# Mixer of a state-space layer: a new order of TensorE's work in a slot, and step factors of two chunks first

**Trace summary.** How to read it: one execution, slowest core, us unless ns; L and a number is a source line. 1 busy time by engine, 2 the same in 40 slices (tenths; PEclk the granted TensorE clock), 3 DMA queues, 4 the chain that set the end, 5 groups by cost and what they waited for, 6 DMA issues and landing times. The chain is left out here.

```text
span 3673.3 us, 64981 instructions
## 1 busy us (share of the span) xinstructions
PE 3174.4 (86%) x17496; PEld 2602.3 (71%) x17496; DVE 2188.7 (60%) x6880; ACT 1133.6 (31%) x3219; POOL 1878.3 (51%) x2517
## 2 busy tenths in 40 slices
PE   8966616999999999999986988898299999999998
PEld 8962215767676767676665888887188888888887
DVE  1124467878777777778652666666255555555554
ACT  0003313444343434344334555554011111111111
POOL 1004333666565656556442677777635445535544
PEclk9985557999999999999997999999599999999999
DMA  7655510001010101000003333332334344433333
GB/s 254 238 180 159 149 33 13 26 24 27 24 26 23 26 23 26 23 26 26 25 20 78 93 94 94 92 95 74 101 66 70 63 72 77 71 59 65 65 62 46
DMA packets 215626, 257.98 MB, mean 70 GB/s; under 512 B 44626, under 2 KB 192115, under 8 KB 214323
## 3 DMA queue, kind: packets, MB, share of 16 engines
q1 hardware_dynamic: 114241, 113.95, 11.7%
q0 software_dynamic: 51200, 64.02, 10.7%
q10 hardware_dynamic: 49937, 77.23, 6.0%
HBM read 116.77 MB, written 140.41 MB: 70 GB/s over the span
## 5 line engine op out<-in xcount | busy, mean ns | idle before, releaser
L1729 POOL DMA_INDIRECT out_rows<-ex_ans,ex_token x256 | 398.7, 1557 | 498.5 <-DVE ex_ans L1821 387.3
L1775 ACT ACTIVATE ex_sil<-ex_bank 128x512 f32<-128x512 f32 x256 | 153.2, 598 | 873.3 <-PE ex_bank L1848 873.3
L1860 PE MATMUL ex_bank<-ex_w,ex_ht 128*128 128x192 f32 x2048 | 342.9, 326 | 0.0
L1860 PEld LDWEIGHTS ex_bank<-ex_w,ex_ht 128*128 128x128 f32 x2048 | 336.0, 190 | 4.9
L1794 DVE TENSOR_TENSOR ex_ht<-ex_sil,ex_bank 128x512 f32<-128x512 f32 x256 | 174.5, 684 | 206.4 <-ACT ex_sil L1775 206.4
L727 POOL TENSOR_TENSOR mx_rn<-mx_rs,mx_half 120x12 f32<-120x12 f32 x112 | 283.4, 2530 | 21.2 <-POOL mx_rs L724 21.2
L992 DVE SCALAR_TENSOR_TENSOR mx_cv<-mx_vb,mx_cw,mx_cv 128x120 f32<-128x120 f32 x1008 | 290.4, 341 | 0.9
L1362 POOL DMA_INDIRECT slots<-ff_z,ff_sidx x224 | 227.0, 1013 | 92.7 <-issue 75.5
L1576 PE MATMUL ff_bank<-ff_w,ff_gt 128*120 128x192 f32 x1344 | 226.7, 329 | 0.0
L1576 PEld LDWEIGHTS ff_bank<-ff_w,ff_gt 128*120 128x120 f32 x1344 | 220.7, 185 | 0.3 <-ACT ff_gt L1403 0.2
L1848 PE MATMUL ex_bank<-ex_zt_low_rest,ex_w_head 128*128 128x512 f32 x512 | 208.1, 406 | 7.5 <-issue 7.5
(11 more groups left out here) (251 smaller groups left out, 7643.4 us busy)
## 6 DMA issues: line engine op xcount, KB each, us to landing
slots<-tk_empty ACTq DMA_DIRECT2D x8, 4224.0 KB, 14.2
ex_z<-slots SPq DMA_DIRECT2D x64, 528.0 KB, 4.3
nm_h<-h_rows SPq DMA_DIRECT2D x28, 360.0 KB, 4.2
x_rows<-nm_x ACTq DMA_DIRECT2D x28, 360.0 KB, 4.8
x_t<-nm_xts ACTq DMA_DIRECT2D x28, 360.0 KB, 5.2
mx_xts<-x_t SPq DMA_DIRECT2D x112, 90.0 KB, 2.4
mx_xin<-x_rows SPq DMA_DIRECT2D x112, 90.0 KB, 1.9
x_rows<-mx_x ACTq DMA_DIRECT2D x112, 90.0 KB, 1.8
```

Of the source, the lines that this page charges most:

```text
L1729: eng.indirect_dma_start(out=out[:, :], out_offset=IndirectOffsetOnAxis(ap=token[:, p, j:j + 1], axis=0), in_=ans[:, p, j, :], in_offset=N ...
L1775: eng.activation(sil[:, f % 2, :], bank[2 + 2 * (f % 2)][:, :], ACT.Silu).then_inc(e["silu"], 1)
L1860: ins = eng.matmul(o, ht[:, p, f, 128 * j:128 * j + 128], w2[:, px, f, :], start=(f == 0), stop=(f == NH - 1))
```

**Timings so far.**

- Median of 3 runs: 3680.66 us (3675.89 to 3685.44)
- Profiled execution: 3675.12 us, its span 3673.3 us
- TensorE busy over the span: 3174.4 us (86%)
- VectorE, ScalarE, GpSimd busy: 60%, 31%, 51%

**Computes.**

```python
def _mixer(x, w_in, conv_w, w_bc, D_skip, w_out):
    gate, vraw, params = jnp.split(x @ w_in, [D_INNER, 2 * D_INNER], axis=-1)
    v = silu(causal_conv4(vraw, conv_w))
    bc = (v @ w_bc).reshape(Bsz, T, N_HEADS, 2, D_STATE)
    Bm, Cm = _l2norm(bc[..., 0, :]), _l2norm(bc[..., 1, :])
    A = softplus(p[..., 0]); dt = sigmoid(p[..., 1]); S = 1.0 / (1.0 + dt * dt * A)
    def step(carry, inp):          # over the tokens
        z = s * (z - d * a * xs + d * bu)
        xs = xs + d * z
        y = einsum('bhn,bhnp->bhp', Ct, xs)
    gated = (y + D_skip * u) * silu(gate)
    return gated @ w_out
```

**Patch.** In TensorE's list the values come ahead of the scores, and the gates ahead of turned. The step factors are made for the first 240 columns (two chunks) before the first slot; the other 600 columns follow, one instruction in each of eight slots without tiles. Their temporary buffer now lies in the gates' buffer, not in `xh`, so the fill of `xh` comes ahead of the wait for the parameters. GpSimd's fill of the second kernel buffer moves behind `local_start(0)`, and the counts of semaphores follow.

```diff
-        tmp_all = xh[:, :, :, :, :].rearrange("s o r k w -> s (o r k w)")[:, 0:TP]
+        tmp_all = sg[0:SEQ, :, :].rearrange("t k n -> t (k n)")[:, 0:TP]
+        early, late = slice(0, 2 * L), slice(2 * L, TP)
...
-                eng.memset(kern[:, 1, :, :], 0.0).then_inc(s_mem, 1)
-                eng.wait_ge(s_mem, 5)
+                eng.wait_ge(s_mem, 4)
...
-                eng.wait_ge(s_prep, 14)
+                eng.wait_ge(s_prep, 15)
                 settle(eng, sp.settled)
                 local_start(0)
+                eng.memset(kern[:, 1, :, :], 0.0).then_inc(s_mem, 1)
...
-                eng.wait_ge(s_prep, 4)
-                eng.activation(tmp_all, tmp_all, ACT.Exp, scale=-1.0).then_inc(s_alink, 1)
-                eng.wait_ge(s_alink, 1)
-                eng.activation(tmp_all, tmp_all, ACT.Ln, bias=1.0).then_inc(s_alink, 1)
-                eng.activation(d_all[:, 0:TP], d_all[:, 0:TP], ACT.Exp, scale=-1.0).then_inc(s_alink, 1)
+                for n, cols in enumerate((early, late)):
+                    eng.wait_ge(s_prep, 6 + n)
+                    eng.activation(tmp_all[:, cols], tmp_all[:, cols], ACT.Exp, scale=-1.0).then_inc(s_alink, 1)
+                    eng.activation(d_all[:, cols], d_all[:, cols], ACT.Exp, scale=-1.0).then_inc(s_alink, 1)
+                    eng.wait_ge(s_alink, 3 * n + 2)
+                    eng.activation(tmp_all[:, cols], tmp_all[:, cols], ACT.Ln, bias=1.0).then_inc(s_alink, 1)
...
-                link(eng.scalar_tensor_tensor(tmp_all, s_all[:, 0:TP], -1.0, s_all[:, 0:TP], ALU.mult, ALU.max))
-                eng.wait_ge(s_alink, 3)
-                sv, dv, nv = s_all[:, 0:TP], d_all[:, 0:TP], n_all[:, 0:TP]
-                (eight instructions on sv, dv, nv)
                 link(eng.memset(xh[:, :, :, :, :], 0.0))
                 link(eng.memset(xinit[:, :, 1:2], 1.0))
+                eng.wait_ge(s_par, 16 * 2 * H)
+
+                def factors(cols, part):
+                    (part 0 to 7: the same eight instructions, on the columns cols)
+
+                for cols in (early, late):
+                    link(eng.scalar_tensor_tensor(tmp_all[:, cols], s_all[:, cols], -1.0, s_all[:, cols], ALU.mult, ALU.max))
+                eng.wait_ge(s_alink, 3)
+                for part in range(8):
+                    link(factors(early, part))
+
+                def late_factors(n):
+                    if n == 0:
+                        eng.wait_ge(s_alink, 6)
+                    if n < 8:
+                        eng.wait_ge(s_prep, 15 + n)
+                        factors(late, n).then_inc(s_prep, 1)
...
                     other(3, new_state)
+                    if tile(0) is None and kernel is not None:
+                        late_factors(2 * kernel[1] + kernel[2])
...
-                mixer_turns(eng, in_order((4, project), (2, states_in), (3, scores), (0, values), (3, scan), (2, turned), (0, gates),
+                mixer_turns(eng, in_order((4, project), (2, states_in), (0, values), (3, scores), (3, scan), (0, gates), (2, turned),
                                           (3, gated), (None, kernel_rows)), boundary)
```

More of the change, by code:

```diff
@@ L838, in boundary @@
                 def boundary(ci):
+                    eng.wait_ge(s_mem, 5)
                     eng.wait_ge(s_ct, AHEAD + ci + 1)
@@ L858, in _ @@
                 link(eng.memset(rows[:, :, :], 0.0))
-                eng.wait_ge(s_par, 16 * 2 * H)
-                link(eng.scalar_tensor_tensor(tmp_all, s_all[:, 0:TP], -1.0, s_all[:, 0:TP], ALU.mult, ALU.max))
-                eng.wait_ge(s_alink, 3)
-                sv, dv, nv = s_all[:, 0:TP], d_all[:, 0:TP], n_all[:, 0:TP]
-                link(eng.scalar_tensor_tensor(nv, sv, 0.0, tmp_all, ALU.max, ALU.add))
-                link(eng.tensor_scalar(dv, dv, 1.0, None, ALU.add))
-                link(eng.reciprocal(dv, dv))
@@ new lines, in factors @@
+                def factors(cols, part):
+                    sv, dv, nv, tv = s_all[:, cols], d_all[:, cols], n_all[:, cols], tmp_all[:, cols]
+                    if part == 0:
+                        return eng.scalar_tensor_tensor(nv, sv, 0.0, tv, ALU.max, ALU.add)
+                    if part == 1:
+                        return eng.tensor_scalar(dv, dv, 1.0, None, ALU.add)
+                    if part == 2:
+                        return eng.reciprocal(dv, dv)
+                    if part == 3:
+                        return eng.tensor_tensor(nv, nv, dv, ALU.mult)
+                    if part == 4:
+                        return eng.tensor_tensor(tv, nv, dv, ALU.mult)
+                    if part == 5:
+                        return eng.tensor_scalar(tv, tv, 1.0, None, ALU.add)
+                    if part == 6:
+                        return eng.reciprocal(sv, tv)
+                    return eng.scalar_tensor_tensor(nv, nv, -1.0, sv, ALU.mult, ALU.mult)
```

**Effect.** The kernel now needs 7.5% more time.

The kernel after takes 3950.36 us (median of 4 runs, 3947.91 to 3965.79) against 3683.05 us before in the same rounds: ratio 1.0748, 95% interval 1.0722 to 1.0773. It is slower by 267 us, where 3850 us was predicted and 3895 us was the upper end of the range.

What follows compares the result with a forecast made beforehand. The prediction took a closed ring of TensorE and ScalarE to bound each mixer slot; 1.3 us for it and 0.3 us for the masking gave 112 x 1.6 = 179 us: 3680.66 + 179 - 10 = 3850 us, range 3790 to 3895.

Steps and rivals of the forecast that it cites:

- The ring: Mixer slots, TensorE and ScalarE: gates put ahead of the transposes of B and C add about 1.3 us a slot.
- The masking: Scan's masked scores: TensorE stalls some 0.55 us for VectorE, less in 49 of 75 slots; taken as 0.3 us.
- The start: Step factors at the mixer's start: some 20 us go, about 12 us return in the first slots; 10 us less net.

**Why the prediction had the side right and the size wrong.**

**Main cause of the measured outcome.** The kernel became 267 us slower (3683.05 to 3950.36 us), mainly because the gates (a TensorE product of 1.29 us) were put ahead of the transposes of B and C, on which ScalarE waits. TensorE and ScalarE form a ring: the transposes release ScalarE, and ScalarE's gated product releases TensorE's project in the same slot. The move lengthens this ring by 1.29 us a slot, and it lets TensorE wait 1.8 us a slot before project, beside which its granted clock falls again and again to the lower level. With the gates' move alone (beside the new step factors) the kernel took 3976.0 us, with the values' move alone 3740.03 us, with neither 3660.73 us.

**The ring: right.** The prediction said that after the transposes ScalarE needs 2.69 us before project can go, that the gates were part of what TensorE did meanwhile, and that moving them puts 1.3 us a slot on the ring. Measured: slots at full clock went from 11.28 to 12.57 us with the gates' move alone, and TensorE's wait before project from 0.5 to 1.8 us.

**The masking: right place, half the size.** Putting the values ahead of the scores lets the scan's masked product wait for VectorE's masking. The prediction gave this 0.55 us where the scores release VectorE and less, down to nothing, in the 49 of 75 slots where VectorE was taken to come late by itself, and took 0.3 us. With that move alone the quiet slots went from 11.28 to 11.87 us, and the fuller slots of a chunk lost about as much (12.0 to 12.6 us where they had 11.3 to 12.1). The reading of the wait table failed: that VectorE was not held by the scores in a slot meant only that it arrived a little later. In the trace of before, from 800 to 1700 us, the masking starts 1.61 us after the scores where it starts earliest, and 1.61 to 2.68 us after them in the 49 slots, so at most 1.07 us later. With the scores later by the values' 1.43 us, VectorE is there first, and in the kernel with both moves the scores hold it in every slot (61 of 61). Both moves make a full-clock slot 13.16 us: 1.88 us more, not 1.6. Over 111 slots that is about 209 us instead of 179. With this term alone set right, the forecast would have been about 3880 us.

**The clock: missing from the sum.** This is the step that failed. The prediction multiplied 112 slots by a price read at full clock, so it put what the longer wait does to the clock at nothing, without a reason. From the first project to the last the granted clock was 0.97 before and 0.91 after. If all that time lies on the ring, a stretch loses (1 - clock) times its length: 0.03 x 1317 = 40 us before, 0.09 x 1601 = 144 us after, about 104 us more. Of the 284 us that this part of the kernel grew, at most some 104 are then clock, which leaves 180 for the ring; and if the ring costs its full 209 us in all slots, 75 are clock. Both splits are estimates from these rows. The Trainium skill, in "TensorE: Matmul & The Clock Gate", section "What's actually happening", says that a gate passes half or all of the clock's pulses by how busy TensorE has been recently. The traces agree in that the clock over this stretch fell from 0.97 to 0.86 when the gates' move made TensorE wait 1.8 us a slot, and rose to 0.98 when the wait was filled.

That the wait is what lowers the clock was shown by filling it. With the gates' move alone, four useless matmuls in the wait left the ring at 12.57 us, raised the clock from 0.86 to 0.98 and made the kernel 180 us faster by the medians (3976.0 to 3796.43 us), 156 us by the two traces between the first and the last project. In the kernel with both moves the same four matmuls raised it from 0.91 to 0.96 and gained about 49 us, although in a slot at a chunk's end project started only 2.70 us after them and 6.92 us after ScalarE was done with its input.

**The start: right.** The prediction took 10 us off for the step factors. With TensorE's list as before, the new step factors alone gave 3660.73 us against 3671.52 us, 11 us. In the traces of the two, 7 us of this lie ahead of the first project (612.0 instead of 619.3 us), so the match to one microsecond is in part luck; the full-clock slot is 11.28 us in both.

**What stays open.** Both moves together are no slower than the gates' move alone (ratios 1.0748 and 1.0835, clocks 0.91 and 0.86), though they have the longer ring and more idle time in it (PE is busy for 11.10 of 13.16 us in a full-clock slot, and for 10.77 of 12.57 us with the gates' move alone). The second stall, for the masking, goes with fewer half-clock stretches; why, no run here shows.

**What to carry to other kernels.**

Where two engines form a ring, a stage that covers the other engine's turn should not be moved ahead of the instruction that releases that engine: here its whole length, 1.29 us, came onto the ring in every turn. A dense TensorE that begins to wait once a slot can also pay in clock, as here from 0.97 to 0.91; price a reordering with the granted clock of the stretch, and allow for it to fall. A table of waits tells who came last, not by how much: before a stage is delayed, compare the two arrival times.

**What the runs showed of the hardware.**

- With the gates' move alone, a slot of 12.57 us at a granted clock of 1.00 ended in a wait of 1.80 us, and the granted clock of the slot after it was 0.88. Project then took 1.82 us instead of 1.24, and that slot 14.19 us. In its section "A second HAM failure mode: psum-queue depth-cycling" the same page of the Trainium skill tells of a clock that swings between its levels where TensorE is idle briefly between groups of matmuls. These traces agree, as only 36 of the 111 slots of this kernel are free of half-clock time, and 93 with the wait filled.
- Work that is used nowhere can make a kernel faster: with the gates' move, 896 more matmul instructions brought the median from 3976.0 to 3796.43 us.
- VectorE's addition of a constant to 840 columns took 7.50 us while GpSimd filled a buffer (the addition from 486.60 to 494.10, the fill's end at 493.64). On 240 columns it took 1.71 us beside a fill (ending at 485.39, the fill at 485.26) and 0.28 us without one. The Trainium skill, in "SBUF — State Buffer", section "Who interferes with whom", says that such an instruction can take the ports that VectorE shares with GpSimd, and that the later of the two then blocks fully. The times agree, as both additions end shortly after the fill beside them, by 0.46 and 0.13 us. The two fills, of the kernel before and of the kernel after:

```profile
483.95 9.69 POOL L646 MEMSET mx_kern<- 120x11520 f32 x1
...
480.04 5.22 POOL L646 MEMSET mx_state<- 96x6144 f32 x1
```
